# Turning one tap-weight matrix into all eight by shifted transposes, and loading overlapping patches of x from DRAM

### What does this kernel compute?

```python
avg = x.mean(axis=(2, 3))
dirs = (avg @ dir_W.T + dir_b).reshape(Bx, HEADS, STRIPS, 2)
dirs = dirs / jnp.maximum(jnp.linalg.norm(dirs, axis=-1, keepdims=True), 1e-06)
# Q, K, V: 1x1 projections of x
off = dirs[:, :, :, None, :] * t[None, None, None, :, None]      # t: 8 steps in -0.5..0.5
g = jnp.clip(base + off, -1.0, 1.0)                              # where each pixel samples, 32 places per head
# sK, sV: bilinear samples of K and V at g
attn = softmax(jnp.einsum('bhpd,bhpkd->bhpk', q, sK) * SCALE)
o = jnp.einsum('bhpk,bhpkd->bhpd', attn, sV)
gn = ((grp - mu) * jax.lax.rsqrt(var + GN_EPS)) * gn_w + gn_b    # grp: one head of one image
out = jnp.einsum('oc,bchw->bohw', Wo, gn) + bo + x
```

### What was edited?

The windows are laid out in DRAM by the host (1.97 MB in place of the padded image's 288 KB) and loaded in four chunks, two on each of two DMA queues; the eight window copies go. Only the tap matrix of place 0 is computed; it is turned by TensorE, put into a zero-padded tile, and the other seven matrices are made from it by shifted transposes and four copies. The probabilities' layout in prblk has blocks innermost instead of heads. Three GpSimd steps (wo_gn, xb) and a ScalarE step (wo_s) move to other engines, the loads of the later packs are reordered, and the order of work on every engine changes around these.

```diff
...
-        prblk = sb("prblk", [128, B, PLACES, BLOCKS, HEADS])
+        prblk = sb("prblk", [128, B, PLACES, HEADS, BLOCKS])
...
-        s_ps, prt_ps, tapst_ps = (bank[1], bank[2]), (bank[1], bank[2]), bank[3]
-        W_BANK = (0, 6, 7, 1, 0, 6, 7, 1)
-        XWT_BANK = (7, 0, 4, 5, 4, 7, 3, 5)
+        s_ps, prt_ps, tapst_ps = (bank[1], bank[2]), (bank[1], bank[2]), bank[0]
+        SHIFTED = (((1,), bank[0][:, 256:512]), ((2, 3), bank[7]), ((4, 5), bank[0]), ((6, 7), bank[7]))
+        W_BANK = (0, 7, 1, 3, 0, 7, 1, 2)
+        XWT_BANK = (7, 4, 5, 6, 3, 4, 5, 6)
         OX_BANK, o_ps = (1, 2, 4, 3), (bank[5], bank[6])
-        cwo_ps = bank[3]
+        cwo_ps = bank[0]
...
         def wait_windows(eng, bi):
-            for on, ready in ((XW_ON_POOL, xw_pool), (XW_ON_ACT, xw_act), (XW_ON_DVE, xw_dve)):
-                if count(on, bi):
-                    eng.wait_ge(ready, count(on, bi))
+            eng.wait_ge(windows_loaded[bi * CHUNKS // NI], 16)
...
-        def xw_copy_aps(bi):
-            part, row, col = xp[:, BI * bi:BI * bi + WI, :].ap
-            rows = xp[:, BI * bi:BI * bi + WI, :]
-            return (xw[:, NJ * bi:NJ * bi + NJ, :, :].rearrange("p n r w -> p n (r w)"),
-                    bass.AP(rows.tensor, rows.offset, [part, [BJ, NJ], row, [1, WJ]]))
...
-                    bank[W_BANK[s]][0:WIN, 0:P].rearrange("p (b k h) -> p b k h", b=B, h=HEADS))
+                    bank[W_BANK[s]][0:WIN, 0:P].rearrange("p (b h k) -> p b k h", b=B, h=HEADS))
...
-            return (prblk[rows, :, places, :, h].rearrange("p b s k -> p b (s k)"),
-                    prt_ps[half][rows, 0:P].rearrange("p (b m) -> p b m", b=B))
+            return (prblk[rows, :, places, h, :],
+                    prt_ps[half][rows, 0:P].rearrange("p (b s k) -> p b s k", b=B, k=BLOCKS))
+        def windows_aps(c):
+            at = slice(BLOCKS // CHUNKS * c, BLOCKS // CHUNKS * (c + 1))
+            return (xw[:, at, :, :].rearrange("p n r w -> p (n r w)"),
+                    windows_d[:, BLOCKS // CHUNKS * WIN * c:BLOCKS // CHUNKS * WIN * (c + 1)])
+        def shifted_aps(i):
+            places, ps = SHIFTED[i]
+            return (taps[0:WIN, :, :, :].rearrange("p i j n -> p (i j n)")[:, P * places[0]:P * (places[-1] + 1)],
+                    ps[0:WIN, 0:P * len(places)])
...
             sync.dma_start(packs["qk"][0:C, :], qk_d).then_inc(qk_loaded, 16)
-            sync.dma_start(xp[:, :, :], xp_d).then_inc(xp_loaded, 16)
+            for c in (0, 2):
+                sync.dma_start(*windows_aps(c)).then_inc(windows_loaded[c], 16)
             sync.dma_start(packs["l0"][:, :], l0_d).then_inc(l0_loaded, 16)
+            sync.dma_start(packs["l1"][:, :], l1_d).then_inc(l1_loaded, 16)
             sync.dma_start(packs["ffn"][:, :], ffn_d).then_inc(ffn_loaded, 16)
...
-            pool.wait_ge(xp_loaded, 16)
-            for bi in XW_ON_POOL:
-                pool.tensor_copy(*xw_copy_aps(bi)).then_inc(xw_pool, 1)
             pool.memset(prblk[:, :, :, :, :], 0.0).then_inc(pr_zeroed, 1)
...
-            pool.wait_ge(l0_loaded, 16)
-            pool.tensor_scalar(wo_gn[:, 1, :], field("l0", "wo"), field("l0", "gn_w"), None, ALU.mult).then_inc(wo_gn_ready, 1)
-            pool.wait_ge(x_loaded, 16)
-            pool.wait_ge(wo_bias_ready, 1)
-            pool.tensor_scalar(xb[:, :], x[:, :], wo_bias[:, :], None, ALU.add).then_inc(xb_ready, 1)
...
             for h in range(HEADS):
                 mm(bank[QK_BANK[h]][:, 0:P], wqk[:, h, :], x[:, :], start=True, stop=True).then_inc(qk_done, 1)
-                if h == 1:
+                if h == 0:
...
             turned_windows(0)
-            turned_windows(1)
-            pe.wait_ge(qk_act, HEADS)
-            pe.wait_ge(qk_dve, HEADS)
-            pe.wait_ge(dirs_ready, 1)
-            for u in range(BLOCKS // GB):
+            keep_busy(3, bank[0])
+            def patches(u):
                 wait_windows(pe, u)
                 if u >= 6:
...
-            wait_units(pe, 5, G_ON_ACT, 8, g_act, g_dve)
-            turned_windows(2)
-            keep_busy(2, bank[1])
+            def turned_taps():
+                pe.wait_ge(tap_ready, 1)
+                for b in range(B):
+                    last = pe.transpose(tapst_ps[:, 128 * b:128 * b + NT], taps[0:NT, 0, 0, 128 * b:128 * b + 128], eye[0:NT, 0:NT])
+                last.then_inc(tapst_done, 1)
+            def shifted_taps(i):
+                places, ps = SHIFTED[i]
+                for n, s in enumerate(places):
+                    for b in range(B):
+                        last = pe.transpose(ps[0:WIN, P * n + 128 * b:P * n + 128 * b + 128],
+                                            taps_t[:, b, PAD - SHIFT[s]:PAD - SHIFT[s] + WIN], eye[:, :])
+                last.then_inc(shifted_done, 1)
+            pe.wait_ge(qk_act, HEADS)
+            pe.wait_ge(qk_dve, HEADS)
+            pe.wait_ge(dirs_ready, 1)
+            patches(0)
+            patches(1)
+            patches(2)
+            patches(3)
+            turned_taps()
+            patches(4)
+            pe.wait_ge(tapst_ready, 1)
+            shifted_taps(0)
+            patches(5)
+            pe.wait_ge(xwt_ready, 1)
+            shifted_taps(1)
+            patches(6)
+            pe.wait_ge(shifted_dve, 1)
+            shifted_taps(2)
+            patches(7)
+            pe.wait_ge(shifted_act, 1)
+            shifted_taps(3)
             def sampled_scores(half):
-                pe.wait_ge(taps_ready, 4 * half + 4)
+                pe.wait_ge(shifted_dve, half + 1)
+                pe.wait_ge(shifted_act, half + 1)
...
-            pe.wait_ge(l0_loaded, 16)
-            mm(cwo_ps[:, 256:384], field("l0", "wo_out"), field("l0", "center"), start=True, stop=True)
-            mm(cwo_ps[:, 384:385], field("l0", "wo"), field("l0", "gn_b"), start=True, stop=True).then_inc(cwo_done, 1)
-            for b in range(B):
-                last = pe.transpose(tapst_ps[:, 128 * b:128 * b + NT], taps[0:NT, 0, 0, 128 * b:128 * b + 128], eye[0:NT, 0:NT])
-            last.then_inc(tapst_done, 1)
...
-                if W_BANK[s] == XWT_BANK[5]:
-                    pe.wait_ge(xwt_ready, 6)
...
+            turned_windows(1)
+            turned_windows(2)
             turned_windows(3)
-            pe.wait_ge(xwt_ready, 3)
             turned_windows(4)
             turned_probabilities(0)
-            pe.wait_ge(xwt_ready, 1)
+            pe.wait_ge(xwt_ready, 2)
             turned_windows(5)
-            pe.wait_ge(tapst_ready, 1)
-            pe.wait_ge(wo_bias_ready, 1)
+            pe.wait_ge(xwt_ready, 3)
             turned_windows(6)
             window_weights(0)
             window_weights(1)
             turned_probabilities(1)
             window_weights(2)
+            pe.wait_ge(xwt_ready, 5)
             window_weights(3)
-            pe.wait_ge(xwt_ready, 4)
             turned_windows(7)
             for s in range(4, PLACES):
                 window_weights(s)
             wait_units(pe, 4, W_ON_ACT, PLACES, w_act, w_dve)
-            keep_busy(3, bank[0])
+            pe.wait_ge(l0_loaded, 16)
+            mm(cwo_ps[:, 256:384], field("l0", "wo_out"), field("l0", "center"), start=True, stop=True)
+            mm(cwo_ps[:, 384:385], field("l0", "wo"), field("l0", "gn_b"), start=True, stop=True).then_inc(cwo_done, 1)
...
             averages(0)
             averages(1)
             averages(2)
+            averages(3)
             pe.wait_ge(wv_ready, 1)
             outputs(0)
-            keep_busy(1, bank[0])
-            averages(3)
             outputs(1)
...
             pe.wait_ge(xb_ready, 1)
             mm(center_ps[:, 0:P], field("l0", "center"), xb[:, :], start=True, stop=False)
+            pe.wait_ge(gsq_ready, 1)
+            mm(gmean_ps[:, 0:2], field("l0", "head_mean"), gmv[:, :], start=True, stop=True).then_inc(gmean_done, 1)
             for s in range(2):
                 mm(t1_ps[s][:, 0:128], xb[:, 128 * s:128 * s + 128], eye[:, :], start=True, stop=False)
-            pe.wait_ge(gsq_ready, 1)
-            mm(gmean_ps[:, 0:2], field("l0", "head_mean"), gmv[:, :], start=True, stop=True).then_inc(gmean_done, 1)
-            keep_busy(4, bank[4])
+            keep_busy(3, bank[4])
...
-            act.dma_start(packs["l1"][:, :], l1_d).then_inc(l1_loaded, 16)
+            for c in (1, 3):
+                act.dma_start(*windows_aps(c)).then_inc(windows_loaded[c], 16)
...
-            act.wait_ge(xp_loaded, 16)
-            act.activation(*xw_copy_aps(XW_ON_ACT[0]), ACT.Copy).then_inc(xw_act, 1)
             act.wait_ge(qk_zeroed, 1)
-            for h in range(HEADS):
...
...
+            qk_copy(0)
+            qk_copy(1)
             act.wait_ge(norm2_ready, 1)
             act.activation(lnorm2[:, :], norm2[:, :], ACT.Ln).then_inc(lnorm_ready, 1)
             act.wait_ge(lnorm_ready, 1)
             act.activation(rnorm[:, :], lnorm2[:, :], ACT.Exp, scale=-0.5).then_inc(rnorm_ready, 1)
```

(188 more changed lines are left out.)

### Where does the old version spend its time?

How to read it: one execution, slowest core, us unless ns; L and a number is a source line. 1 busy time by engine, 2 the same in 40 slices (tenths; PEclk the granted TensorE clock), 3 DMA queues, 4 the chain that set the end, 5 groups by cost and what they waited for, 6 DMA issues and landing times.

```text
span 64.4 us, 1982 instructions
## 1 busy us (share of the span) xinstructions
PE 52.8 (82%) x829; PEld 38.6 (60%) x829; DVE 39.6 (62%) x113; ACT 32.4 (50%) x73; POOL 10.5 (16%) x27
## 2 busy tenths in 40 slices
PE   4999938792869858999996958799989999769940
PEld 1336827591569656869974725365547979336730
DVE  2804998999999968452131640553996307699870
ACT  2402963799953999960202053342022948359800
POOL 5700999400000320000000000000000000453000
DMA  0989400000000000000000000000000000000002
GB/s 0 253 278 360 189 7 0 0 10 0 0 10 0 0 5 0 0 10 0 0 10 0 0 0 0 0 0 5 10 0 0 0 0 10 0 0 0 0 0 82
DMA packets 1240, 2.00 MB, mean 31 GB/s; under 512 B 144, under 2 KB 720, under 8 KB 1232
## 3 DMA queue, kind: packets, MB, share of 16 engines
q1 hardware_dynamic: 800, 1.35, 6.0%
q10 hardware_dynamic: 432, 0.53, 2.7%
HBM read 1.75 MB, written 0.13 MB: 29 GB/s over the span
## 4 chain that ended last, share of the span: by engine, by line
PE 44%; ACT 19%; DVE 17%; DMA 8%; issue 5%; POOL 2%; SPq 1%; DVEq 0%; ACTq 0%; POOLq 0%
DMA xp<-x_padded 8%; PE psum L508 6%; PE psum L473 5%; PE psum L377 4%; PE psum L596 3%; PE psum L573 3%; PE psum L607 3%; ACT hat_x L729 3%; DVE taps L909 3%; ACT dist_x L726 3%; DVE qk L854 3%; ACT xwt L708 2%; PE psum L631 2%; ACT prblk L743 2%; PE psum L520 2%
## 5 line engine op out<-in xcount | busy, mean ns | idle before, releaser
L377 PE MATMUL psum<-idle_bf 128*128 128x512 bf16 (+1 forms) x33 | 10.7, 431 | 0.9 <-POOL idle_bf L328 0.9
L360 POOL TENSOR_SCALAR xn2t<-t,tmv,trstd 128x64 f32<-128x64 f32 x2 | 1.1, 577 | 32.7 <-ACT trstd L812 32.7
L377 PEld LDWEIGHTS psum<-idle_bf 128*128 128x128 bf16 x33 | 3.2, 111 | 5.2 <-issue 2.8
L426 PE MATMUL psum<-qk,xw 128*64 128x64 f32 (+1 forms) x128 | 4.5, 223 | 1.8 <-ACT qk L704 1.0
L1011 DVE TENSOR_REDUCE spread<-psum 128x2 f32<-128x512 f32 x8 | 4.9, 685 | 1.4 <-PE psum L573 1.4
L408 PE MATMUL psum<-eye,xw 128*120 128x128 f32 x32 | 4.3, 273 | 1.4 <-ACT g L721 1.4
L426 PEld LDWEIGHTS psum<-qk,xw 128*56 128x56 f32 (+1 forms) x128 | 4.0, 134 | 2.3 <-ACT qk L704 1.2
L805 ACT ACTIVATE pe<-psum 128x512 f32<-128x512 f32 x8 | 4.1, 603 | 2.0 <-PE psum L596 2.0
L473 PE MATMUL psum<-prblk,taps_t 128*120 128x128 f32 x32 | 4.2, 279 | 0.9 <-ACT prblk L743 0.6
L473 PEld LDWEIGHTS psum<-prblk,taps_t 128*120 128x120 f32 x32 | 3.7, 183 | 1.5 <-DVE prblk L950 0.9
L408 PEld LDWEIGHTS psum<-eye,xw 128*120 128x120 f32 x32 | 3.6, 137 | 1.6 <-ACT g L721 1.5
(11 more groups left out here) (148 smaller groups left out, 107.7 us busy)
## 6 DMA issues: line engine op xcount, KB each, us to landing
pack_ffn<-pack_ffn_dram SPq DMA_DIRECT2D x1, 481.5 KB, 6.5
pack_l<-pack_l_dram SPq DMA_DIRECT2D x1, 322.0 KB, 5.7
xp<-x_padded SPq DMA_DIRECT2D x1, 288.0 KB, 5.1
pack_l<-pack_l_dram ACTq DMA_DIRECT2D x1, 257.0 KB, 5.4
pack_mid<-pack_mid_dram ACTq DMA_DIRECT2D x1, 135.5 KB, 2.6
x<-x_dram ACTq DMA_DIRECT2D x1, 128.0 KB, 2.5
out_dram<-fin SPq DMA_DIRECT2D x2, 64.0 KB, 1.6
pack_qk<-pack_qk_dram SPq DMA_DIRECT2D x1, 96.0 KB, 2.7
```

Source lines behind the costliest of these rows:

```text
L377: mm(free[:, 0:width], idle_bf[:, :].to_broadcast([128, 128]), idle_bf[:, :].to_broadcast([128, width]), start=True, stop=True)
L426: last = mm(bank[G_BANK[u]][part, PLACES * BH * m:PLACES * BH * (m + 1)], window(n)[:, part], qk[:, PLACES * n:PLACES * n + PLACES, :, :], ...
```

### What were the times without the change?

| | |
|---|---|
| median of 3 runs | 66.01 us (65.71 to 66.42) |
| the profiled execution, its own time | 66.15 us |
| its span in the profile | 64.4 us |
| busy in the span: PE, PEld, DVE, ACT, POOL | 52.8, 38.6, 39.6, 32.4, 10.5 us |
| granted clock of TensorE | 1.00 in every stretch |
| read from HBM | 1.75 MB |
| load of the padded x | 288 KB, issued at 1.33 us, landed at 6.46 us |
| first patch product / first scores / first averages | 9.62 / 17.46 / 28.99 us |
| last of the group mean's products ends | 36.46 us |

### What did the forecast say?

Loads and small steps bound the start, then one tight chain of TensorE, ScalarE and VectorE up to the averages. 1.4 + 0.3 + 0.9 + 0.45 + 0.1 = 3.1 us off 66.01 gave 62.9 us, between 61.9 and 64.7.

### Did it help?

The kernel now needs 3.4% less time.

The kernel after takes 63.79 us (median of 4 runs, 63.54 to 63.95) against 66.22 us for the kernel before in the same comparison: ratio 0.9655, 95% interval 0.9575 to 0.9734. The span falls from 64.4 to 61.9 us.

The account below looks back on a forecast made before the run.

Parts of the forecast that it names:

- the shifted transposes: Tap weights before the scores: seven matrices by transposes bring second scores from 18.71 to near 17.3 us, saving 1.4 us.
- TensorE's list: From first patch product near 10.1 us: 4.1 us patches, 0.3 turning the tap, 1.8 shifts; first scores near 16.5.
- The layout of the probabilities: Copies of probabilities writing runs of 32: 0.64 to about 0.42 us each, two in a row, 0.3 on the path.
- The order of averages and outputs: Fourth averages no longer behind first outputs and a filler, last ox copy hidden: 0.9 us saved.
- Turning the residual behind the group mean: After the outputs: turning the residual moves behind the group mean, 0.45 us saved.
- a VectorE scaling for a ScalarE one: Among the later steps: a VectorE scaling in place of ScalarE's saves 0.1 us.
- the doubled traffic: Loads: no loss expected; as slowdown risk, patch products 4 us later, about 67 us; slower by over 1%: 0.05.

### Why the time fell by less than forecast, and for another reason

The forecast was 62.9 us, between 61.9 and 64.7; it came to 63.79, a gain of 2.4 us where 3.1 was summed. The range held, the account of the gain did not: the largest term, 1.4 us for the shifted transposes, was a loss, and a gain that no term had, from the window copies, stood in its place. That the total came within 0.9 us of the forecast is in this part luck. In the profiles the 2.4 us up to the group mean are 1.1 up to the second scores, 0.3 from there to the window weights, 0.7 to the averages and 0.3 to the end of the outputs.

**Main cause.** The gain comes from taking the window copies away, above all because GpSimd's work no longer lies beside VectorE's steps on the way to the offsets. With the windows from DRAM put alone into the kernel before, it took 64.46 us against 66.17: 1.7 of the 2.4 us. About 1.0 of it (0.4 to 1.4 by the interval of that comparison, below) is one blocked step. In the kernel before, the timeline reads

```profile
8.34 1.80 POOL L342 MEMSET prblk<- 128x2048 f32 x1
9.37 1.26 DVE L871 TENSOR_SCALAR norm<-norm 128x32 f32<-128x32 f32 x1
9.43 1.45 DVE L874 COPY xw<-xp 128x480 f32<-128x480 f32 x1
10.08 0.52 POOL L344 MEMSET wv_heads<- 128x512 f32 x1
```

A VectorE step of 32 elements takes 1.26 us and ends at 10.63, as GpSimd's second fill ends at 10.60. After the change GpSimd has nothing to wait for, zeroes both tiles by 5.0 us, and the step takes

```profile
7.21 0.18 DVE L894 TENSOR_SCALAR norm<-norm 128x32 f32<-128x32 f32 x1
```

That this is a cause and not a coincidence was tried: with only these two fills moved ahead of GpSimd's copies, and all copies kept, the kernel before took 65.41 us against 66.45, the step 0.21 us, and the second scores started at 17.31 us, against 18.71 before and 17.04 with the windows from DRAM. With the padded image and the copies put back into the kernel after, the step took 2.70 us and the kernel 68.89; with the two fills moved ahead there as well, 0.18 and 65.23 us. The Trainium skill, page "SBUF — State Buffer", section "Who interferes with whom", has VectorE and GpSimd share one pair of SBUF ports under an exclusive lock, which a tensor_scalar from SBUF to SBUF can need; the traces agree, with 1.26 and 2.70 us against 0.17 to 0.21 for the same step. They show more waiting than the section's rule, by which the one that comes second is held until the first has finished: the step of 2.70 us started beside a GpSimd copy and ended only with the second of the two fills that followed it.

**The step that failed: 1.4 us for making seven tap matrices by shifted transposes.** It was argued that the last five tap weights held the second scores to 18.71 us and that the transposes would bring them to 17.3. The first half is what the chain of waits shows, but the tap weights were late because the offsets were late. With the windows alone and all eight tap products on VectorE, the second scores started at 17.04 us; the kernel after reached only 17.6. With everything of the change but the shifted transposes it was 16.53, and the kernel took 62.54 and 62.30 us in two comparisons, against 63.79. So the shifts cost 1.3 to 1.5 us by these medians, 1.7 to 2.0 by the ratios to the kernel before, and 1.2 in the profiles up to the averages: they put 2.5 us of transposes into TensorE's list at a time when TensorE, without them, had waits of 1.59 and 0.50 us and needed only 3.9 us for the patch products. The gain was booked to the part of the change that touches the last row of the wait, not to the part that moves its start.

**TensorE's list was mis-sized.** The forecast had 6.2 us from the first patch product to the scores (4.1 for patches, 0.3 and 1.8 for transposes); it took 6.9 (9.96 to 16.87). Its own terms, from a start at 10.1, lead to 16.3 for the first scores, where it wrote 16.5. Each group of 16 patch instructions between transposes takes 0.61 us where 64 in a row take 2.05, and each four transposes 0.58, not 0.52. Of the 1.4 forecast at the second scores, 1.1 was there, but by the earlier offsets and not by the transposes.

**The layout of the probabilities, 0.3 forecast, was worth more.** The copy of 32x256 went from 0.63 to 0.38 us on ScalarE and from 0.61 to 0.41 on VectorE. With the old layout put back the kernel took 64.46 us, 0.67 more (0.4 by the ratios, with intervals that overlap), and its profile lost 0.86 us between the first patch product and the averages, because the copies stand on the path in both halves, not only in the first. The Trainium skill, page "SBUF — State Buffer", section "Door 1: The DMA port swizzle", has SBUF in lines of 16 bytes and says that "each access that crosses to a new line pays a penalty"; the old layout wrote each element 16 bytes behind the last, and the trace agrees.

**The order of averages and outputs, 0.9 forecast, showed 0.27 in the profile** (6.16 us from the averages' start to the outputs' end before, 5.89 after). The filler and the wait for the last copy of averages did go: with the same order and no hole (the kernel without the shifted transposes) the averages and outputs took 5.17 us, 0.99 less than before. In the kernel after a hole of 0.45 us opens just after the fourth averages begin (98 of 128 products are done), and the products around it lose a further 0.26 of their pipelining (3.07 + 1.12 against 3.93 us). With the old order put back the kernel took 64.84 us, 1.05 more (0.8 by the ratios, 0.65 in the profile), which is near the forecast's size. What the hole is stays open: it was 0.45 us in the kernel after, 0.18 with the old layout of the probabilities and absent with the windows undone, and TensorE's products are the same in all three. The kernel before has none, and with only GpSimd's two fills moved it has one of 0.25 us.

**Turning the residual behind the group mean, 0.45 forecast, gave 0.03** (1.31 us from the outputs' end to the group mean before, 1.28 after). TensorE's two turnings had hidden VectorE's statistics; with them gone the chain runs through three VectorE steps of 0.31, 0.22 and 0.23 us and their handovers, which take as long. The other link of the prediction, a VectorE scaling for a ScalarE one, gave its 0.1.

**What held.** In the profile of the kernel after, the doubled traffic did not delay the first patch product: the first chunk landed at 8.13 us, and TensorE waited 0.56 us for it before a turning and fillers, but the first patch product at 9.96 (forecast 10.1) started 0.10 us behind the end of VectorE's key copies (9.86). No later chunk held TensorE. There is little to spare: in one profile of the kernel without the shifted transposes the first chunk landed at 8.67 us, and the first patch product started at 10.01, right behind the fillers and 0.54 us after the key copies.

### What carries over to other kernels?

When a chain of waits ends in a row of equal steps, ask what started the row: a part that removes the steps and a part that lets them start earlier claim the same microseconds, and only one of them can have them. Compare the duration of a small VectorE step with its like elsewhere; one that takes seven times as long, and ends with a GpSimd instruction, is blocked, and moving GpSimd's fills to the load time was worth about 1.0 us here by itself. Before work is moved onto an engine that has waits, add up whether its list then becomes the longest.

### What did the runs show of the hardware that was not expected?

- A VectorE tensor_scalar over 32 elements, SBUF to SBUF, took 1.26 and 2.70 us beside GpSimd copies and fills, and 0.17 and 0.18 us with GpSimd idle. It waited through several GpSimd instructions in a row, fills included, which read nothing. Not every row of them holds it: with the fills early it met GpSimd's short copies (128x32) in one run and a GpSimd product (128x128) in the other, and took 0.18 and 0.21 us. What decides this was not tried.
- Small VectorE steps with two SBUF inputs were slowed beside GpSimd copies too, by less: 0.46 us for the sum of squares beside a copy, 0.19 without, and 0.18 beside a fill alone.
- With the windows undone TensorE's last filler ended at 8.8 us and its next work began at 13.93; the granted clock was 1.00 up to 10 us, 0.66 in the mean from 10 to 12, and 0.50 from 12 to 16, and the first 64 patch instructions took 3.67 us instead of 2.05.
- The start of the first products with x varied from 5.1 to 6.1 us between kernels whose TensorE lists were the same up to there, with no wait in the profile to account for it; the products and fillers just before them took longer (the two key weight products 0.78 to 1.22 us, the three fillers 0.82 to 1.46). It moves a single profile by as much as some of the parts measured here, so parts were read within a stretch and not from the span's start.
